# Causal mask as rows of the stacks, V projected in the slots of two key groups, normalised x on ScalarE in the projection phase

## The chip, the cores and the metric

The kernel runs on one core of one Trainium2 chip. The metric is the device time of one execution in microseconds (us). Its engines are named as in the profile: PE (TensorE), PEld (its weight loads), DVE (VectorE), ACT (ScalarE), POOL (GpSimd) and SP (SyncE, which here only issues transfers).

## What is computed

One layer of a language model over 16 sequences of 256 tokens, width 512. The middle part, attention, is the one that the change touches:

```python
h = _L0_tok_ref(x, ...)                       # embedding, projection, RMS norm
h = h + _L0_attn_ref(_layernorm(h), wq, wk, wv, wo)
h = h + _L0_ffn_ref(_layernorm(h), w_gate, w_up, w_down)

# attention: 32 query heads, 8 key heads, 16 wide; a key head serves 4 query heads
q = (x @ wq.T) ; k = (x @ wk.T) ; v = (x @ wv.T)
q, k = _apply_rope(q, cos, sin), _apply_rope(k, cos, sin)
attn = einsum('bhqd,bhkd->bhqk', q, k) * SCALE
attn = where(causal, -inf, attn)              # causal: key after query
out = einsum('bhqk,bhkd->bhqd', softmax(attn), v)
return out @ wo.T
```

## The kernel before

The program has three stages, one after the other: `embed_stage`, `attend_stage`, `ffn_stage`. Only the middle one changes. It treats one sequence at a time. Each engine runs its own program, written as a function `it(i, c, n)` per engine; `schedule` calls it for i = 0 to 17, so PE's it(i) stands beside ACT's it(i), and semaphores alone tie them. The order inside each engine is the order of the code. Iteration i works on four sequences at once:

- `project(i+1)`: PE makes Q and K of sequence i+1 in three units (u = 0, 1 and 2) and, ahead of unit 2, V (`project_values`, into a bank of the transposed scores). ACT copies each unit out of PSUM (`a_qe`, L719) and V (`a_vst`, L716).
- The rotary embedding of sequence i+1: DVE swaps pairs (`swap_pairs`), POOL multiplies (`cosine`, L536, and `sine`, L629), DVE adds (`rotated`). The result is split into three bf16 parts (`parts`; ACT's `part`, POOL's `rest`, L540; the last `rest` of a sequence comes after POOL's seventh `causal`).
- SP writes the parts to memory (`out_parts`) and, once all three have landed, reads them back as **stacks** (`in_stacks`): for each of six combinations of parts 16 rows of Q and of K, in two halves of four key heads each. One bf16 product over 96 such rows gives an fp32-like score. Then SP loads `hb`, the rows of a later sequence (`load_h`, L557).
- `scores(i, g)` for each of the 8 key heads g ("groups"): PE adds the mask by a product with an identity (`a_mask`, `a_idb`), then the products Q by K. DVE takes row maxima (`maxima`). They go to three more rows of the Q stack (`stack_maxima`, three transfers on ACT's queue).
- `scores_t(i-1, g)`: transposed scores of the sequence before, less the maximum, into three banks (L896, L898), `exps` on ACT (L733), causal zeros on POOL (`causal`, L643), `values` on PE (L910, L912), g two behind. `scores_t(g)` writes the banks that `exps(g-1)` reads, so the two take turns.
- `out_project(i-2)` on PE, residual and statistics on DVE.
- `normed(i+2)`: DVE normalises x of sequence i+2 from `hb` into `xn` behind groups 4 and 6, for `turn_x(i+2)` on PE at the iteration's end.

The loads of `hb` run like this: SP's it(i) ends with `load_h(i + 3)`; DVE's it(i) reads sequence i+2, so what it(i) reads has been issued by SP's it(i-1), behind the stacks of sequence i:

```python
                if has(i, 0, B - 3):
                    sp.wait_ge(xn_set, QT * (i + 3))
                    load_h(i + 3)
```

Of the kernel before, what the change touches and what calls it, by code (L numbers as in the profile page):

```python
# [39 lines left out]
MROWS = 3  # L40
RMS_EPS, LN_EPS, Q_EPS = 1e-6, 1e-5, 1e-5
# [407 lines left out]
def attend_stage(nc, h_d, cos_d, sin_d, mask_d, pick_d, wq_d, wgq, wuq, idf, stat1, pq_d, pk_d, h2_d, mvs, stage, hb):  # L449
# [7 lines left out]
    with ExitStack() as ctx:  # L457
# [10 lines left out]
        maskf, mask = sb("a_maskf", [P, P], F32), sb("a_mask", [P, P], BF16)  # L468
        idb = sb("a_idb", [P, P], BF16)
# [11 lines left out]
        K = sb("a_K", [P, 2, G, S], BF16)  # L481
# [6 lines left out]
        dsum, rden = sb("a_dsum", [P, S], F32), sb("a_rden", [P, S], F32)  # L488
        spr = sb("a_spr", [P, 2, S], F32)
# [6 lines left out]
        whi_set, wlo_set, const_set = sem("a_whi_set"), sem("a_wlo_set"), sem("a_const_set")  # L496
        h_in = sem("a_h_in")
        xn_set, xT_ps, xhi_set, xlo_set = (sem(n) for n in ("a_xn_set", "a_xT_ps", "a_xhi_set", "a_xlo_set"))
        proj_ps, qe_set, vst_set, v_set = sem("a_proj_ps"), sem("a_qe_set"), sem("a_vst_set"), sem("a_v_set")
# [14 lines left out]
        held = sem("a_held")  # L514
# [33 lines left out]
        def _(sp):  # L548
            sp.dma_start(cos[:, :], cos_d).then_inc(c_in, 16)
            sp.dma_start(sin[:, :], sin_d).then_inc(c_in, 16)  # L550
            sp.dma_start(maskf[:, :], mask_d).then_inc(c_in, 16)
# [16 lines left out]
            def in_stacks(i, c, b):  # L568
# [3 lines left out]
                for stack, d, w in ((Q, pq_d, REP), (K, pk_d, 1)):  # L572
                    src = d[c].rearrange("a (g d) t n -> a d g (t n)", d=HD)[:, :, half, :]
                    dst = stack[:, c, b * w * G // 2:(b + 1) * w * G // 2, :].rearrange("p (g t) n -> p g (t n)", t=w)
                    for r, a in enumerate(Q_PART if stack is Q else K_PART):
                        sp.dma_start(dst[r * HD:(r + 1) * HD], src[a]).then_inc(stack_in[c][b], 16)

            def start():
                sp.wait_ge(xn_set, QT)
                load_h(1)  # L580
                sp.wait_ge(xn_set, 2 * QT)
# [3 lines left out]
                in_stacks(0, 0, 1)  # L585
                for n, w in enumerate((wgq, wuq)):
# [31 lines left out]
        def _(pool):  # L618
# [45 lines left out]
            def start():  # L664
                pool.memset(V[:, :, :, :, :].rearrange("p c q g d -> p (c q g d)"), 1.0).then_inc(ones_set, 1)
                pool.wait_ge(ones_set, 1)
                pool.memset(K[KROWS:KROWS + MROWS, :, :, :].rearrange("p c g s -> p (c g s)"), 1.0).then_inc(ones_set, 1)
                pool.wait_ge(ones_set, 2)
                pool.wait_ge(c_in, 64)
# [34 lines left out]
        def _(act):  # L704
# [4 lines left out]
            def project(i):  # L709

                for u, (t0, n) in enumerate(UNIT):
                    if u == NU - 1:
                        act.wait_ge(proj_ps, (NU + 1) * i + NU)
                        if not (isinstance(i, int) and i == 0):
                            act.wait_ge(v_set, 2 * i)
                        act.activation(vst[:, :, :, :, :].rearrange("p q a g d -> p (q a g d)"), bank(TB + 2), ACT.Copy)\  # L716
                            .then_inc(vst_set, 1)
                    act.wait_ge(proj_ps, (NU + 1) * i + (u + 1 if u < NU - 1 else NU + 1))
                    act.activation(qe[:, t0:t0 + n, :].rearrange("p t s -> p (t s)"),  # L719
                                   bank(SB + u)[:, 0:n * S], ACT.Copy).then_inc(qe_set, 1)  # L720

# [41 lines left out]

            def stack_maxima(i, c):
# [4 lines left out]
            def start():  # L769
# [735 lines left out]
```

## Time and profile before

| | us |
|---|---|
| time before, median of 3 runs | 1414.08 (1411.45 to 1416.73) |
| the profiled execution, its own time | 1414.18 |
| its span in the trace | 1412.4 |
| PE busy | 1283.6 (91% of the span) |
| DVE busy | 1060.3 (75%) |
| ACT busy | 700.7 (50%) |
| POOL busy | 539.0 (38%) |
| attention stage, about | 343 to 1039 |

Busy shares are of the whole span, over three stages with different limits. What the change is worth is read in the attention stage alone, iteration by iteration. Times in a timeline count from the start of the span. "Idle before" names what ended the engine's wait.

### The profile page before, as it was taken

The numbers are of one execution on the slowest core, as the hardware profiler recorded it, in microseconds if no ns is written. First come the engines' busy times: TensorE is split into PE (matmuls) and PEld (weight loads), VectorE is DVE, ScalarE is ACT, GpSimd is POOL, SyncE is SP. The second block draws the span as 40 slices with busy tenths as digits, with TensorE's granted clock in tenths as the row PEclk, the third lists the DMA queues.
The fourth block names the chain that finished last, engine by engine and source line by source line (L and its number), as shares of the span: only waits on it lengthen the run. The fifth ranks groups of instructions, "written<-read, shape, count | busy, mean of one in ns | idle before, by whom it ended". The sixth has DMA issues, their size and how long they took to land. (4 is left out here: it accounts for less than half of the span.)

```text
span 1412.4 us, 26435 instructions
## 1 busy us (share of the span) xinstructions
PE 1283.6 (91%) x8672; PEld 858.5 (61%) x8672; DVE 1060.3 (75%) x2008; ACT 700.7 (50%) x1016; POOL 539.0 (38%) x686
## 2 busy tenths in 40 slices
PE   5999999996788999999999999998649999999997
PEld 4887878885665666777777776665323444444442
DVE  4566575775558788988898888887458888888884
ACT  3523233222316566555555555564426666666664
POOL 6344333311436776666666666773300000000000
PEclk9999999998769999999999999999879999999999
DMA  7647565423494555666666665553044555555553
GB/s 255 223 141 242 121 223 137 148 93 133 97 221 75 102 121 118 119 114 118 130 130 130 109 111 113 117 106 65 34 146 109 134 138 130 134 143 128 127 126 97
DMA packets 187305, 185.64 MB, mean 131 GB/s; under 512 B 98672, under 2 KB 132720, under 8 KB 185712
## 3 DMA queue, kind: packets, MB, share of 16 engines
q1 hardware_dynamic: 176736, 156.87, 47.1%
q0 software_dynamic: 7680, 25.17, 6.7%
q10 hardware_dynamic: 2832, 2.89, 0.9%
q8 instruction: 30, 0.49, 0.1%
q14 instruction: 27, 0.22, 0.1%
HBM read 115.92 MB, written 47.19 MB: 115 GB/s over the span
## 5 line engine op out<-in xcount | busy, mean ns | idle before, releaser
L733 ACT ACTIVATE stage<-a_ps 128x1536 f32<-128x1536 f32 x128 | 185.7, 1451 | 74.7 <-PE a_ps L898 74.7
L643 POOL TENSOR_SCALAR_AFFINE_SELECT stage<-stage 128x512 f32<-128x512 f32 x256 | 159.2, 645 | 59.4 <-ACT stage L733 56.0
L1005 DVE TENSOR_REDUCE a_mx<-a_ps 128x4 f32<-128x1024 f32 x128 | 156.1, 1220 | 5.1 <-PE a_ps L880 5.1
L1311 PE MATMUL f_psA<-wgq,f_xq 128*128 128x512 bf16 x512 | 133.8, 384 | 24.4 <-DMA f_xq<-f_xb 12.6
L1290 ACT ACTIVATE f_th<-f_psA,f_sc 128x512 f32<-128x512 f32 x128 | 87.0, 680 | 93.4 <-PE f_psA L1311 93.2
L1311 PE MATMUL f_psA<-wuq,f_xq 128*128 128x512 bf16 x512 | 133.1, 383 | 0.0
L1367 DVE SCALAR_TENSOR_TENSOR f_hh<-f_th,f_psA 128x512 f32<-128x512 f32 x128 | 87.5, 683 | 54.7 <-ACT f_th L1290 52.8
L1323 PE MATMUL f_psD<-f_wdq,f_hq 128*128 128x512 bf16 x512 | 117.2, 382 | 6.4 <-DMA f_hq<-f_hs 6.3
L1002 DVE TENSOR_REDUCE a_mx<-a_ps 128x4 f32<-128x512 f32 x128 | 87.9, 687 | 35.5 <-PE a_ps L871 35.5
L253 PE MATMUL e_psY<-e_whi,e_xhi 128*128 128x512 f32 x384 | 107.2, 402 | 7.3 <-DVE e_xlo L366 7.3
L285 ACT ACTIVATE e_sq<-e_y 128x512 f32<-128x512 f32 x32 | 20.2, 632 | 185.3 <-DVE e_y L371 185.3
L366 DVE TENSOR_TENSOR e_xlo<-e_psT,e_xhi 128x512 fp32r<-128x512 f32 x96 | 60.4, 684 | 60.0 <-ACT e_xhi L274 60.0
L1311 PEld LDWEIGHTS f_psA<-wgq,f_xq 128*128 128x128 bf16 x512 | 46.9, 98 | 96.1 <-DVE f_hh L1367 24.5
L896 PE MATMUL a_ps<-a_Q,a_K 99*128 99x512 bf16 x256 | 78.7, 389 | 29.2 <-ACT stage L733 24.1
L253 PE MATMUL e_psY<-e_wlo,e_xhi 128*128 128x512 f32 x384 | 103.8, 392 | 0.0
L253 PE MATMUL e_psY<-e_whi,e_xlo 128*128 128x512 f32 x384 | 103.2, 391 | 0.0
L536 POOL TENSOR_TENSOR a_rot<-a_qe,a_cos 128x512 f32<-128x512 f32 (+1 forms) x45 | 55.4, 1231 | 124.4 <-ACT a_qe L719 124.4
L880 PE MATMUL a_ps<-a_K,a_Q 96*128 96x256 bf16 x512 | 96.3, 282 | 0.0
L1323 PEld LDWEIGHTS f_psD<-f_wdq,f_hq 128*128 128x128 bf16 x512 | 50.1, 98 | 68.6 <-issue 7.9
L1311 PEld LDWEIGHTS f_psA<-wuq,f_xq 128*128 128x128 bf16 x512 | 50.5, 99 | 61.7 <-issue 2.2
L1267 ACT ACTIVATE f_h<-f_hh,f_sc 128x1024 f16<-128x1024 f32 x64 | 73.0, 1142 | 28.7 <-DVE f_sc L1416 28.7
L910 PE MATMUL a_ps<-stage,a_V 128*32 128x256 f32 x1024 | 85.3, 395 | 1.4 <-POOL stage L643 1.4
(160 smaller groups left out, 2864.0 us busy)
## 6 DMA issues: line engine op xcount, KB each, us to landing
a_Q<-pq_scratch SPq DMA_DIRECT2D x192, 128.0 KB, 5.5
e_raw<-in_w_ffn SPq DMA_DIRECT2D x12, 1024.0 KB, 7.8
pq_scratch<-a_parts SPq DMA_DIRECT2D x32, 384.0 KB, 2.6
h_scratch<-e_h SPq DMA_DIRECT2D x32, 256.0 KB, 2.4
hb<-h_scratch SPq DMA_DIRECT2D x16, 512.0 KB, 5.8
stage<-h_scratch SPq DMA_DIRECT2D x16, 512.0 KB, 7.2
h_scratch<-stage SPq DMA_DIRECT2D x16, 512.0 KB, 6.5
f_hb<-h_scratch SPq DMA_DIRECT2D x32, 256.0 KB, 2.8
```

Source lines behind the costliest of these rows:

```text
L253: m = pe.matmul(psY[:, u % 2, :], a[:, u % 2, k, :], w[:, k, :], start=(n == 0 and k == 0), stop=(n == 2 and k == KC - 1))
L643: pool.affine_select(out=v, in_=v, compare_op=ALU.is_ge, fill=0.0, base=0, pattern=[[0, REP], [1, P]], channel_multiplier=-1).then_inc(cau ...
L733: act.activation(PR[:, g % 3, :], bank(TB, 3), ACT.Exp, scale=HD ** -0.5).then_inc(exp_set, 1)
L880: m = pe.matmul(bb[:, j, :], Q[0:KROWS, c, REP * g + 2 * b + j, P:2 * P], K[0:KROWS, c, g, :], start=False, stop=True, skip_group_check=True)
L896: pe.matmul(bank(TB + b), K[0:R, c, g, 0:P], Q[0:R, c, REP * g + 2 * b:REP * g + 2 * b + 2, :], start=True, stop=True)
L910: pe.matmul(o, V[:, c, 0, g, :], PR[:, g % 3, j * S:(j + 1) * S], start=True, stop=False, tile_position=(0, 32 * j), skip_group_check=True)
L1002: dve.reduce_max(mx[:, 0, REP * g:REP * (g + 1)], bank(SB).rearrange("p (h k) -> p h k", h=REP), axis=AX.X)\
L1005: dve.reduce_max(mx[:, 1, REP * g:REP * (g + 1)], bank(SB + 1, 2).rearrange("p (h k) -> p h k", h=REP), axis=AX.X)\
L1290: act.activation(th[:, n % 2, :], psA[:, GB + n % 2, :], ACT.Tanh, scale=sc[:, u, TG:TG + 1]).then_inc(th_set, 1)
L1311: m = pe.matmul(psA[:, b + n % 2, :], xq[:, u, k, :], w[:, k, n * D:(n + 1) * D], start=(k == 0), stop=(k == KD - 1))
L1323: m = pe.matmul(psD[:, :], hq[:, s, k, :], wdq[:, k, :], start=(k == 0), stop=(k == KF - 1))
L1367: dve.scalar_tensor_tensor(hh[:, u % 2, n * D:(n + 1) * D], th[:, n % 2, :], 1.0, psA[:, UB + n % 2, :], ALU.add, ALU.mult).then_inc(hh_se ...
```

## The change

1. **Mask.** The causal mask becomes 26 more rows of the stacks (Q rows and K rows with fixed values, `fixed_rows`, loaded once per buffer). A score product now runs over 125 rows, and the mask products go. The rows of the maxima lie between, so `in_stacks` sets them to zero each time (`zero_d`). The K stack gets 128 more columns, a second copy of its first 128 keys, with its own transfer for each of the six combinations.
2. **V.** `project_values(i+1, q)` moves from the projection to behind `scores(i, q)`, q = 0 and 1, and writes a bank of the value products. Its copy out of PSUM (`raw_values`) moves to behind `exps(2)`.
3. **Normalised x.** `normed(i+2)` moves from DVE to ACT, behind the copies of units 0 and 1. SP's order stays as it was.
4. Small things: the copy of the statistics goes to ACT (`spreads`), the reciprocal is taken in place, four iterations instead of two are written out ahead of the loop.

```diff
@@ schedule
-            for i in range(2):
+            for i in range(4):
                 it(i, i % 2, i // 2)
-            with eng.Fori(0, (last - 1) // 2) as pair:
+            with eng.Fori(1, (last - 1) // 2) as pair:
@@ SP, in_stacks
-                for stack, d, w in ((Q, pq_d, REP), (K, pk_d, 1)):
...
-                    for r, a in enumerate(Q_PART if stack is Q else K_PART):
-                        sp.dma_start(dst[r * HD:(r + 1) * HD], src[a]).then_inc(stack_in[c][b], 16)
+                sp.dma_start(Q[KROWS:KROWS + MROWS, c, heads, :], zero_d).then_inc(stack_in[c][b], 16)
+                for r, a in enumerate(Q_PART):
+                    sp.dma_start(Q[r * HD:(r + 1) * HD, c, heads, :].rearrange("p (g t) n -> p g (t n)", t=REP), q[a])\
+                        .then_inc(stack_in[c][b], 16)
+                for r, a in enumerate(K_PART):
+                    rows = slice(r * HD, (r + 1) * HD)
+                    sp.dma_start(K[rows, c, half, 0:S], k[a]).then_inc(stack_in[c][b], 16)
+                    sp.dma_start(K[rows, c, half, S:KCOLS], k[a, :, :, 0:P]).then_inc(stack_in[c][b], 16)
+
+            def fixed_rows(c):
+
+                sp.dma_start(K[KROWS:ROWS, c, :, :].rearrange("p g n -> p (g n)"), k_rows_d).then_inc(rows_in[c], 16)
+                sp.dma_start(Q[KROWS + MROWS:ROWS, c, :, :].rearrange("p h n -> p (h n)"), q_rows_d).then_inc(rows_in[c], 16)
@@ ACT, project
                 for u, (t0, n) in enumerate(UNIT):
...
                     act.activation(qe[:, t0:t0 + n, :].rearrange("p t s -> p (t s)"),
                                    bank(SB + u)[:, 0:n * S], ACT.Copy).then_inc(qe_set, 1)
+                    if u < QT and has(i, 1, B - 1):
+                        normed(i + 1, u)
@@ ACT, new functions
+            def normed(i, q):
+                if q == 0:
+                    act.wait_ge(h_in, 16 * i)
+                    act.wait_ge(xT_ps, i)
+                    act.sem_inc(held, 1)
+                r, m = (stat1[:, k, bass.ds(QT * i + q, 1)] for k in range(2))
+                act.activation(xn[:, q, :], hb[:, q, :], ACT.Identity, bias=m, scale=r).then_inc(xn_set, 1)
+
+            def spreads(i):
+                act.wait_ge(mv_set, i + 1)
+                act.sem_inc(held, 1)
+                act.activation(mvs[:, bass.ds(QT * i, QT), :], mv[:, :, :], ACT.Copy).then_inc(mvs_set, 1)
@@ PE, scores
-                mk = mask[:, :].rearrange("p (o k) -> p o k", o=1)
-                pe.matmul(bank(SB), idb[:, :], mk.to_broadcast([P, REP, P]), start=True, stop=False, skip_group_check=True)
                 for j in range(REP):
-                    m = pe.matmul(bank(SB)[:, j * P:(j + 1) * P], Q[0:KROWS, c, REP * g + j, 0:P],
-                                  K[0:KROWS, c, g, 0:P], start=False, stop=True, skip_group_check=True)
+                    m = pe.matmul(bank(SB)[:, j * P:(j + 1) * P], Q[0:ROWS, c, REP * g + j, 0:P],
+                                  K[0:ROWS, c, g, 0:P], start=True, stop=True, skip_group_check=True)
@@ PE, it
                     if has(i, 0, B):
                         scores(i, c, n, g)
+                    if has(i, 0, B - 1) and g < QT:
+                        project_values(i + 1, g)
@@ DVE, it
-                    if has(i, 0, B - 2) and g in (4, 6):
-                        q = (g - 4) // 2
-                        if q == 0:
-                            dve.wait_ge(h_in, 16 * (i + 2))
-                            dve.wait_ge(xT_ps, i + 2)
-                        normed(i + 2, q)
```

How the change moves instructions is shown at three places of the repeated loop body.

SP, from the writing of the last parts to the load of `hb`, before:

```order
L565 DMA pk_scratch<-a_parts 128x3x256 [waits a_p2_set]
...
L576 DMA a_Q<-pq_scratch 16x4x1024 [waits a_parts_out]
L576 DMA a_Q<-pq_scratch 16x4x1024 x5
L576 DMA a_K<-pk_scratch 16x4x256 x6
L576 DMA a_Q<-pq_scratch 16x4x1024 [waits a_t_ps]
...
L557 ISA [waits a_xn_set]
L557 DMA hb<-h_scratch 128x2x512
```

The same place of the changed kernel (the pair L580, L581 comes six times in each half):

```order
L564 DMA pk_scratch<-a_parts 128x3x256 [waits a_p2_set]
...
L574 DMA a_Q<-in_zero 3x4096 [waits a_parts_out]
L576 DMA a_Q<-pq_scratch 16x4x1024 x6
L580 DMA a_K<-pk_scratch 16x4x256
L581 DMA a_K<-pk_scratch 16x4x128
...
L574 DMA a_Q<-in_zero 3x4096 [waits a_t_ps]
...
L556 ISA [waits a_xn_set]
L556 DMA hb<-h_scratch 128x2x512
```

A half has 19 transfers instead of 12, so 38 instead of 24 stand between the parts and the load of `hb`, which keeps its place behind them.

ACT, the projection phase of the loop body up to the first exponential, before:

```order
L719 ACTIVATE a_qe<-a_ps 128x512 [waits a_proj_ps]
L718 REGISTER_ALU
L719 ACTIVATE a_qe<-a_ps 128x512 [waits a_proj_ps]
...
L716 ACTIVATE a_vst<-a_ps 128x512 [waits a_v_set]
L718 REGISTER_ALU
L719 ACTIVATE a_qe<-a_ps 128x256 [waits a_proj_ps]
```

The same place of the changed kernel:

```order
L723 ACTIVATE a_qe<-a_ps 128x512 [waits a_proj_ps]
L779 ISA
L783 ISA [waits a_h_in,a_xT_ps]
L783 ACTIVATE a_xn<-hb,stat 128x512
L722 REGISTER_ALU
L723 ACTIVATE a_qe<-a_ps 128x512 [waits a_proj_ps]
L783 ISA
L783 ACTIVATE a_xn<-hb,stat 128x512
L722 REGISTER_ALU
L723 ACTIVATE a_qe<-a_ps 128x256 [waits a_proj_ps]
```

Between the copies of units 0 and 1 there is now a wait for the load of `hb` (`a_h_in`), and the copy of V has gone.

PE, the first group of the loop body, before (`a_wv` is V's weight):

```order
L849 MATMUL a_ps<-a_wv,a_xhi 128x256 x4
L852 MATMUL a_ps<-a_wv,a_xlo 128x128 x4
...
L898 MATMUL a_ps<-a_Q,a_K 128x512
...
L869 MATMUL a_ps<-a_mask,a_idb 128x512 [waits a_qe_set]
L871 MATMUL a_ps<-a_K,a_Q 128x128 x4
L878 MATMUL a_ps<-a_mask,a_idb 128x2x128
L880 MATMUL a_ps<-a_K,a_Q 128x256 x2
```

The same place of the changed kernel:

```order
L925 MATMUL a_ps<-a_Q,a_K 128x512
...
L903 MATMUL a_ps<-a_K,a_Q 128x128 [waits a_qe_set]
L903 MATMUL a_ps<-a_K,a_Q 128x128 x3
L909 MATMUL a_ps<-a_K,a_Q 128x256 x4
L877 ISA [waits a_vst_set]
L880 MATMUL a_ps<-a_wv,a_xhi 128x256 [waits a_den_set]
L880 MATMUL a_ps<-a_wv,a_xhi 128x256 x3
L883 MATMUL a_ps<-a_wv,a_xlo 128x128 x4
```

The mask products have gone, and half of V's products stands behind the scores; the wait for all three copies of the projection (`a_qe_set`) is still ahead of the first score.

## Rows read from the trace of the kernel before

**Rows 1.** Windows: us, busy by engine, PEclk, DMA share, GB/s

```profile
577.74:598.76 21.02, 20.01 (x209) 12.03 (x209) 19.52 (x28) 16.00 (x20) 19.05 (x26) 1.00 0.33 113
569.95:608.41 38.46, 37.45 (x352) 27.13 (x351) 34.54 (x59) 22.07 (x31) 26.39 (x35) 1.00 0.61 118
877.60:916.06 38.46, 37.45 (x352) 27.13 (x351) 34.53 (x58) 22.07 (x31) 26.39 (x35) 1.00 0.61 118
```

**Rows 2.** Timeline of PE, one iteration: start, us, what [idle before <-releaser]

```profile
575.60 0.63 PE L849 MATMUL a_ps<-a_wv,a_xhi 128*128 128x256 f32 x4
...
577.39 0.68 PE L838 MATMUL a_ps<-a_xhi,a_whi 128*128 128x256 f32 x4
...
578.85 0.61 PE L896 MATMUL a_ps<-a_Q,a_K 99*128 99x512 bf16 x2
...
581.30 0.61 PE L896 MATMUL a_ps<-a_Q,a_K 99*128 99x512 bf16 x2 [0.52 <-ACT stage L733]
...
581.96 0.38 PE L869 MATMUL a_ps<-a_mask,a_idb 128*128 128x512 bf16 x1
582.17 0.39 PE L871 MATMUL a_ps<-a_K,a_Q 96*128 96x128 bf16 x4
...
597.09 0.59 PE L896 MATMUL a_ps<-a_Q,a_K 99*128 99x512 bf16 x2
```

**Rows 3.** Timeline of ACT, the same iteration's projection

```profile
574.03 0.63 ACT L754 ACTIVATE a_aohi<-a_un 128x512 fp32r<-128x512 f32 x1 [1.07 <-DVE a_un L1030]
...
575.80 0.60 ACT L719 ACTIVATE a_qe<-a_ps 128x512 f32<-128x512 f32 x1 [0.65 <-PE a_ps L838]
...
579.05 0.38 ACT L719 ACTIVATE a_qe<-a_ps 128x256 f32<-128x256 f32 x1 [0.78 <-PE a_ps L838]
579.79 1.45 ACT L733 ACTIVATE stage<-a_ps 128x1536 f32<-128x1536 f32 x1 [0.36 <-PE a_ps L898]
```

**Rows 4.** Timeline of POOL, seventh group and last part

```profile
596.89 1.22 POOL L643 TENSOR_SCALAR_AFFINE_SELECT stage<-stage 128x512 f32<-128x512 f32 x2 [0.32 <-ACT stage L733]
598.08 0.68 POOL L540 TENSOR_TENSOR a_parts<-a_rot,a_parts 128x256 bf16<-128x256 f32 x1
```

**Rows 5.** Timeline of SP's queue: start, us, issues

```profile
598.78 0.36 SPq L565 DMA_DIRECT2D pk_scratch<-a_parts  x1
600.83 2.66 SPq L576 DMA_DIRECT2D a_Q<-pq_scratch  x6
603.53 2.79 SPq L576 DMA_DIRECT2D a_K<-pk_scratch  x6
...
612.65 0.40 SPq L557 DMA_DIRECT2D hb<-h_scratch  x1
```

**Rows 6.** DMA issues in 348:350: count, KB, us to landing

```profile
hb<-h_scratch SPq DMA_DIRECT2D x1, 512.0 KB, 3.6
```

**Rows 7.** The same in 609:620

```profile
hb<-h_scratch SPq DMA_DIRECT2D x1, 512.0 KB, 6.5
```

**Rows 8.** The same in 412:425

```profile
hb<-h_scratch SPq DMA_DIRECT2D x1, 512.0 KB, 7.7
```

**Rows 9.** The same in 609.5:611

```profile
a_K<-pk_scratch SPq DMA_DIRECT2D x3, 32.0 KB, 7.4
```

**Rows 10.** The same in 611:612.5

```profile
a_K<-pk_scratch SPq DMA_DIRECT2D x3, 32.0 KB, 6.6
```

**Rows 11.** Timeline of SP's queue in iteration 1

```profile
415.93 0.43 SPq L557 DMA_DIRECT2D hb<-h_scratch  x1
```

**Rows 12.** Timeline of ACT in iteration 1, unit 1

```profile
420.55 0.60 ACT L719 ACTIVATE a_qe<-a_ps 128x512 f32<-128x512 f32 x1 [2.23 <-PE a_ps L838]
```

**Rows 13.** Timeline of PE in iteration 16, after a long wait

```profile
995.54 1.03 PE L896 MATMUL a_ps<-a_Q,a_K 99*128 99x512 bf16 x2 [5.13 <-ACT stage L733]
...
998.54 1.04 PE L896 MATMUL a_ps<-a_Q,a_K 99*128 99x512 bf16 x2 [1.54 <-ACT stage L733]
```

**Rows 14.** Window within it, columns as in rows 1

```profile
998.00:999.00 1.00, 0.46 (x2) 0.19 (x3) 0.00 (x0) 0.48 (x1) 0.35 (x1) 0.50 0.00 0
```

More of the change, by code:

```diff
@@ L797, in it @@
                             part(i + 1, g - 3, 1)
+                    if has(i, 3, B + 2) and g == 1:
+                        spreads(i - 3)
+                    if has(i, 0, B - 1) and g == 2:
+                        raw_values(i + 1)
                     if has(i, 1, B + 1) and g >= 3 and g % 2:
@@ L905, in values @@
                     pe.wait_ge(v_set, 2 * (i + 1))
+                if g == 2 and has(i, 0, B - 2):
+                    pe.wait_ge(vst_set, i + 3)
                 if g % 2 == 0:
@@ L938, in start @@
                 project(0)
-                pe.wait_ge(const_set, 2)
-                pe.wait_ge(ones_set, 2)
+                pe.wait_ge(wlo_set, 3)
+                for q in range(QT):
+                    project_values(0, q)
+                pe.wait_ge(ones_set, 1)
                 turn_x(1)
@@ L1055, in statistics @@
                 link(m)
+                if not (isinstance(i, int) and i == 0):
+                    dve.wait_ge(mvs_set, i)
                 for q in range(QT):
@@ L1442, in build_program @@
         mvs = sb("mvs", [P, NT, 2], F32)
-        attend_stage(nc, h_d, a["cos"], a["sin"], a["mask"], a["pick"], wq_d, wgq, wuq, idf, stat1,
+        attend_stage(nc, h_d, a["cos"], a["sin"], *(a[n].bitcast(BF16) for n in ("q_rows", "k_rows", "zero")), a["pick"], wq_d, wgq, wuq, idf, stat1,
                      pq_d, pk_d, h2_d, mvs, stage, hb)
@@ L1472, in shape_constants, with causal_rows @@
     pick = np.stack([half == 0, half == 1] + [(half == o) & lone[t] for o in range(2) for t in range(4)], axis=1)
-    return cos, sin, mask, pick.astype(np.float32)
+    return cos, sin, pick.astype(np.float32)
+def causal_rows():
+    first = CAUSAL * np.arange(CROWS)[:, None]
+    inside = np.arange(P)[None, :] - first
+    step = 25.0 * np.clip(inside, 0, CAUSAL - 1)
+    q = np.where(inside < 0, 2.0 ** 74, np.where(inside < CAUSAL, 2.0 ** (49.0 - step), 0.0))
+    k = np.where((inside >= 0) & (inside < CAUSAL), 2.0 ** (step - 50.0), 0.0)
+    q_rows = np.tile(np.concatenate([-q, -q], axis=1), (1, NH))
+    k_rows = np.concatenate([k, k, np.zeros_like(k)], axis=1)
+    k_rows = np.tile(np.concatenate([np.ones((MROWS, KCOLS)), k_rows]), (1, NKV))
+    zero = np.zeros((MROWS, NH // 2 * S))
+    return [np.ascontiguousarray(v.astype(np.float32)).view(np.uint16)[:, 1::2] for v in (q_rows, k_rows, zero)]
 def kernel(x, L0_tok_unigram_table, L0_tok_ngram_table, L0_tok_W, L0_tok_b, L0_tok_norm_w, L0_attn_wq,
@@ L1491 @@
     w_ffn = np.concatenate([np.asarray(L0_ffn_w_gate).T, np.asarray(L0_ffn_w_up).T, down])
-    cos, sin, mask, pick = shape_constants()
+    cos, sin, pick = shape_constants()
+    q_rows, k_rows, zero = causal_rows()
     arrays = dict(ids=ids, uni=L0_tok_unigram_table, ngram=L0_tok_ngram_table, W=L0_tok_W, b=L0_tok_b,
```

111 lines of the change are left out of this document (54 added, 57 removed).

## The prediction

> **What bounds the kernel now.** I read the page first: PE is the busiest engine over the whole span, but the change touches the attention stage alone, so the stage has to be read by itself. The windows of single iterations come next [rows 1]. Iteration 5 (569.95 to 608.41) and iteration 13 (877.60 to 916.06) both last 38.46 us, and PE is busy for 37.45 of them, DVE for 34.54, POOL for 26.39 and ACT for 22.07. The iterations between them repeat to the hundredth; PE sets the pace. PE's timeline then shows where even PE waits: in the first groups, 0.52 us for an exponential [rows 2]. Scores and exponential take turns over three banks, one turn is 581.30 - 578.85 = 2.45 us, and no PE work can be saved below that. Last I read SP's queue, because the change adds to it and nothing there is counted as busy [rows 5]: the last parts are issued at 598.78, the stacks from 600.83, and the load of `hb` at 612.65, which is 4.2 us after PE has begun the next iteration. It lands 6.5 us later, at 619.1 [rows 7]. Today nobody minds: DVE reads it behind group 4.
>
> **What is removed.** V's products leave the projection: 577.39 - 575.60 = 1.79 us of PE [rows 2]; they return in groups 0 and 1, where the mask's going and the 0.52 us wait make room (0.90 us each). The mask costs 582.17 - 581.96 = 0.21 us for 512 columns, and as much again for the two halves: 0.42 us a group. Of that only what lies above the turn of 2.45 us is won: the seven turns from 578.85 to 597.09 took 18.24 us [rows 2] and would take 17.15, so 1.09, and 0.42 in the last group. If nothing new waited, an iteration would take 38.46 - 1.79 - 1.09 - 0.42 = 35.2 us. DVE loses two normalisations and a copy; it is not what PE waits for, so I cost that at nothing. The exact zero rows, the 125 rows instead of 96 and the longer K change no product's column count: nothing either.
>
> **What is added: a loop.** SP now issues 38 transfers instead of 24 between the parts and `hb`, and ACT must have `hb` before it may copy unit 1 of the projection. Behind that copy stand, on ACT, the other normalisation, the copy of unit 2 and the exponentials; on PE, the first score (it waits for all three copies); on POOL, which needs unit 1, the rotation and all parts, without which SP cannot go on to the stacks and the next `hb`. So the time from one landing of `hb` to the next is a closed chain, and its length is the new iteration:
>
> (a) Landing to the end of unit 1's copy: a normalisation of 128x512 at ACT's 0.63 us for such a tile and the copy of 0.60 [rows 3]: 1.3 us with the registers between.
>
> (b) Unit 1's copy to the last part. Today 576.40 to 598.76 is 22.4 us [rows 3, 4]. At least it is POOL's own work: 19.05 of these 21.02 us it is busy [rows 1], so 19.4. But PE will have stood idle. Counted from unit 1's copy, PE ends an iteration at about 30, its projection and first transposed scores 7.9 later, and may go on only one microsecond after the next such copy, some 9 us of idling. After a wait of 5.13 us [rows 13] the trace shows PEclk 0.50 [rows 14], the 1.2 GHz level, and a turn of 998.54 - 995.54 = 3.00 instead of 2.45 us [rows 13]. So: unit 2's copy ends at +1.1; scores of group 0, 1536 columns at 1.2 GHz, 1.3; half of V at that clock 1.8; transposed scores to the exponential 3.00 - 1.51 = 1.5; exponential 1.45: `exps(1)` ends at +7.1. Five more turns of 2.45, `exps(6)` ends at +19.4 to +19.6; zeros and last part 598.76 - 596.89 = 1.9 [rows 4]. That makes 21.5 us. With four turns at 3.00 and slow products further on, 23.8. I take 21.5.
>
> (c) Last part to first stack issue: 600.83 - 598.76 = 2.1 us [rows 4, 5].
>
> (d) 38 issues: six of Q take 603.53 - 600.83 = 2.70, one of K 2.79 / 6 = 0.465, a zero row as much as a Q. Twice (0.45 + 2.70 + 12 x 0.465) = 17.5; today's 24 took 11.8, 0.49 each [rows 5], which would make 18.7. I take 17.6.
>
> (e) Issue of `hb` to landing: 3.6 with an empty queue [rows 6], 6.5 today behind the stacks [rows 7]. The queue has time to empty while the many small copies are issued, so nearer the first: 4.0.
>
> Sum 1.3 + 21.5 + 2.1 + 17.6 + 4.0 = **46.5 us an iteration** instead of 38.46. The bounds: 1.3 + 19.4 + 2.1 + 17.5 + 3.6 = 43.9 and 1.3 + 23.8 + 2.1 + 18.7 + 6.5 = 52.4; I think 49.5 a realistic upper end, since the long landing belongs to a full queue.
>
> A K copy of 32 KB lands 7.4 us after its issue in one stretch and 6.6 in the next [rows 9, 10]: three copies were issued in 1.4 us and 0.8 was made up, so one takes the DMA engines (1.4 - 0.8) / 3 = 0.2 us, less than the 0.465 that SP needs to issue it. That is why (d) goes by SP's issues. The Trainium skill ("DMA: Bandwidth & Descriptors", Bandwidth) says that transfers under 64 KB are dominated by descriptors and lists 0.95 us for 64 KB and 0.68 us for 4 KB. By that rule the 32 KB copy would take over 0.7 us; the trace disagrees. Of the new 16 KB copies no row speaks, and by the rule, an estimate, twelve of them would cost 8 us and make the sum about 51 us an iteration.
>
> **The sum.** The first `hb` that can be late is the one of iteration 1. Its issue today, 415.93 [rows 11], moves by 14 more issues for each of two sequences, 2 x 6.5, and two for the fixed rows of the second buffer, 1.0: 429.9. It takes 7.7 to land today, behind 4 MB of other weights [rows 8], 4 with little in front; I take 435.9, and unit 1's copy ends at 437.2. Today that is 420.55 + 0.60 = 421.2 [rows 12]: 16.0 later. Twelve turns of the loop follow up to iteration 13: 12 x 46.5 = 558.0. Today the same copy of iteration 13 ends at 576.40 + 8 x 38.46 = 884.1, which is 462.9 after 421.2: 95.1 later. Iteration 13 from there on is quicker by 1.5 (its groups), iteration 14, which normalises nothing, by 3.3, iteration 15 by about 1. So 16.0 + 95.1 - 5.8 = +105. The profiled execution's own time was 1414.18, level with the median of 1414.08: **1519 us**. Each microsecond of the loop is 12 us of the result: 1488 at 43.9, 1555 at 49.5.
>
> **Rivals.** Within 0.5% is about what a measurement of this kernel cannot tell from no change.
>
> Faster, 1368 us: `hb` is there in time. Then 14 iterations save 3.3 us each. The point from which this decides is the end of unit 0's copy, some 5 us after PE has begun its iteration. Today's issue, 4.2 us after it, with the shortest landing of 3.6 already misses that by 3 us; against it also stand 14 more issues, 6.5 us. Only if I read the index of the load wrongly by one iteration does it hold. Chance 0.07.
>
> Late, but no closed loop, about 1450 us: some link has slack that I don't see, so that an iteration comes out midway between 35.2 and 46.5, at 41 us, 13 x 2.5 us more than today. Against it: every link waits for the one ahead of it in program order. Chance 0.06.
>
> The small copies cost the DMA engines as much as large ones, 1580 us: today's 24 copies begin at 600.83 and the last lands at about 612.2 + 6.6 = 618.8; less the 3.6 us of an empty queue that is 14.4 us, 0.6 each. At 0.6 for each of 38 it is 22.8 instead of 17.6 us, 51.7 us an iteration. It decides from 0.46 us a copy on, where the DMA engines overtake SP. For it: nothing in the rows is as small as these; this is also what the skill's rule comes to. Against it: [rows 9, 10]. Chance 0.07.
>
> The forecast, 43.9 to 49.5 us an iteration: 0.80. With the parts of the rivals that lie next to it, the range is 1475 to 1558. Faster 0.07, the same 0.01, slower 0.92.
>
> **What would show it.** In the trace of the changed kernel: iterations of equal length near 46.5 us from iteration 2 to 13; before ACT's first normalisation an idle time of about 8 us put down to the transfer of `hb`; PE idle just as long before its first score, PEclk 0.5 behind it for 4 to 7 us; POOL idle between its `sine` of unit 0 and its `cosine` of unit 1; 38 issues in about 17.6 us. If the exponentials still stand in line 35 us apart and `hb` lands before unit 0's copy ends, the forecast is wrong from (a) on. If the loop is right and the time is not, (b) and (d) are the terms to look at: they hold 39 of the 46.5 us.

## The result and the profile after

The changed kernel takes **1539.59 us** (median of 6 runs, 1537.29 to 1550.47); the kernel before, on the same chip, 1416.37 (6 runs, 1411.45 to 1419.18). The ratio is 1.0886, with a 95% interval of 1.0862 to 1.091: 8.9% slower, 123 us. The forecast was 1519 us in a range of 1475 to 1558. The profiled execution is the slowest of the six, 1550.47 us.

The page of the kernel after. A group of instructions has its busy time and the mean of one in ns, then the idle time ahead of it and what ended most of that:

```profile
PE 1266.3 (82%) x8288; PEld 838.3 (54%) x8288; DVE 1023.5 (66%) x1964; ACT 715.1 (46%) x1058; POOL 533.4 (34%) x685
...
L903 PE MATMUL a_ps<-a_K,a_Q 125*128 125x128 bf16 x512 | 57.3, 242 | 172.1 <-ACT a_qe L723 157.8
...
L783 ACT ACTIVATE a_xn<-hb,stat 128x512 f32<-128x512 f32 x28 | 22.6, 807 | 165.7 <-DMA hb<-h_scratch 165.7
```

It is not more work: PE has 17 us less than before, DVE 37 and POOL 6, and ACT, which took over the normalisations, 14 more at 46% of the span. What is new is waiting: ACT stands 165.7 us in front of its 28 normalisations, for `hb`, and PE 157.8 us in front of the scores, for ACT's copies. The windows of two iterations, against [rows 1], each cut from one copy of unit 1 to the next:

```profile
core 0: us, PE busy (x) PEld busy (x) DVE busy (x) ACT busy (x) POOL busy (x), PEclk, DMA share, GB/s
640.58:688.64 48.06, 36.99 (x326) 26.32 (x326) 32.34 (x55) 22.05 (x33) 26.40 (x35) 0.86 0.48 94
...
836.40:884.50 48.10, 36.96 (x327) 26.30 (x326) 32.32 (x55) 23.05 (x34) 26.29 (x36) 0.85 0.62 100
```

48.1 us where there were 38.46, with PE idle for 11 of them. One turn of the loop, on each engine in it. ACT's timeline (start, duration, then in brackets the idle time ahead and what ended it), against [rows 3]:

```profile
639.28 0.81 ACT L783 ACTIVATE a_xn<-hb,stat 128x512 f32<-128x512 f32 x1 [13.26 <-DMA hb<-h_scratch]
640.00 0.58 ACT L723 ACTIVATE a_qe<-a_ps 128x512 f32<-128x512 f32 x1
640.48 0.80 ACT L783 ACTIVATE a_xn<-hb,stat 128x512 f32<-128x512 f32 x1
641.18 0.37 ACT L723 ACTIVATE a_qe<-a_ps 128x256 f32<-128x256 f32 x1
641.45 1.44 ACT L746 ACTIVATE stage<-a_ps 128x1536 f32<-128x1536 f32 x1
...
688.35 0.81 ACT L783 ACTIVATE a_xn<-hb,stat 128x512 f32<-128x512 f32 x1 [12.25 <-DMA hb<-h_scratch]
```

POOL's, against [rows 4]: the wait for unit 1's copy, and the last part.

```profile
640.65 1.27 POOL L536 TENSOR_TENSOR a_rot<-a_qe,a_cos 128x512 f32<-128x512 f32 x1 [12.01 <-ACT a_qe L723]
...
661.32 0.67 POOL L540 TENSOR_TENSOR a_parts<-a_rot,a_parts 128x256 bf16<-128x256 f32 x1
```

SP's, against [rows 5]: last part out, zero rows and Q of the first half, the same of the second, and the load of `hb`.

```profile
662.02 0.36 SPq L564 DMA_DIRECT2D pk_scratch<-a_parts  x1
664.08 0.29 SPq L574 DMA_DIRECT2D a_Q<-in_zero  x1
664.43 4.05 SPq L576 DMA_DIRECT2D a_Q<-pq_scratch  x6
...
674.42 0.27 SPq L574 DMA_DIRECT2D a_Q<-in_zero  x1
674.73 2.65 SPq L576 DMA_DIRECT2D a_Q<-pq_scratch  x6
...
683.86 0.41 SPq L556 DMA_DIRECT2D hb<-h_scratch  x1
```

PE's, against [rows 2], and the granted clock in the window of its idle time and in three behind it:

```profile
641.61 0.61 PE L903 MATMUL a_ps<-a_K,a_Q 125*128 125x128 bf16 x4 [12.90 <-ACT a_qe L723]
```

```profile
633.00:641.60 8.60, 0.00 (x0) 0.00 (x0) 0.86 (x3) 2.32 (x5) 0.94 (x1) 0.53 0.73 209
641.60:645.60 4.00, 3.99 (x19) 3.16 (x20) 3.69 (x6) 1.81 (x2) 4.00 (x5) 0.50 0.01 2
645.60:649.60 4.00, 4.00 (x38) 2.77 (x37) 2.61 (x3) 2.85 (x4) 2.87 (x5) 0.81 0.00 0
649.60:654.60 5.00, 5.00 (x60) 2.70 (x61) 4.10 (x6) 4.88 (x8) 4.78 (x7) 1.00 0.01 3
```

The reader follows one `hb` round: it lands (639.28), unit 1 is copied (to 640.58), POOL works through to the last part (661.99), SP issues 38 stack transfers (664.08 to 683.86) and only then the next `hb`, which ACT starts on at 688.35. SP issues `hb` at 440.14 for the first time inside the loop and at 1016.06 twelve turns later, 47.99 us a turn.

### The profile page after: what moved, and what is told of

It is laid out like the page before. It is cut to its first block and busy times, and to the rows that moved or that the text cites. A ratio compares the mean times of both kernels' runs of the same rounds, so it can differ in the third digit from the quotient of the medians.

```text
span 1548.7 us, 25631 instructions
## 1 busy us (share of the span) xinstructions
PE 1266.3 (82%) x8288; PEld 838.3 (54%) x8288; DVE 1023.5 (66%) x1964; ACT 715.1 (46%) x1058; POOL 533.4 (34%) x685
## 5 line engine op out<-in xcount | busy, mean ns | idle before, releaser
L903 PE MATMUL a_ps<-a_K,a_Q 125*128 125x128 bf16 x512 | 57.3, 242 | 172.1 <-ACT a_qe L723 157.8
L1339 PE MATMUL f_psA<-wgq,f_xq 128*128 128x512 bf16 x512 | 133.7, 384 | 24.7 <-DMA f_xq<-f_xb 12.7
L903 PEld LDWEIGHTS a_ps<-a_K,a_Q 125*128 125x128 bf16 x512 | 35.0, 107 | 206.6 <-ACT a_qe L723 113.8
L923 PE MATMUL a_ps<-a_Q,a_K 99*128 99x512 bf16 x256 | 86.4, 423 | 15.9 <-ACT stage L746 11.1
L783 ACT ACTIVATE a_xn<-hb,stat 128x512 f32<-128x512 f32 x28 | 22.6, 807 | 165.7 <-DMA hb<-h_scratch 165.7
L909 PE MATMUL a_ps<-a_K,a_Q 125*128 125x256 bf16 x512 | 89.5, 305 | 5.4 <-DVE a_mx L1038 5.4
```

What stands on the lines that cost most here:

```text
L903: m = pe.matmul(bank(SB)[:, j * P:(j + 1) * P], Q[0:ROWS, c, REP * g + j, 0:P], K[0:ROWS, c, g, 0:P], start=True, stop=True, skip_group_ch ...
L909: m = pe.matmul(bank(SB + 1, 2)[:, j * S:(j + 1) * S], Q[0:ROWS, c, REP * g + j, P:2 * P], K[0:ROWS, c, g, P:KCOLS], start=True, stop=True ...
L923: pe.matmul(bank(TB + b), K[0:R, c, g, 0:P], Q[0:R, c, REP * g + 2 * b:REP * g + 2 * b + 2, :], start=True, stop=True)
L1339: m = pe.matmul(psA[:, b + n % 2, :], xq[:, u, k, :], w[:, k, n * D:(n + 1) * D], start=(k == 0), stop=(k == KD - 1))
```

## The experiments

Two theories stood at the start. **L**, the closed loop: everything between the landing of `hb` and the next load of `hb` is paid in full in each of twelve turns. **R**, the rival: the new waits are only symptoms, and the time is lost to the number or the smallness of the transfers, or to ACT and PE, which got more to do at the iteration's start. A third, **W**, grew out of the first runs. "Spacing" below is the mean distance of SP's issues of `hb` inside the stage, the length of an iteration: 38.39 us in the kernel before (459.42 to 881.70, eleven).

**Load first.** Only the place of the load in SP's program is changed.

```diff
+                if has(i, 0, B - 3):
+                    sp.wait_ge(xn_set, QT * (i + 3))
+                    load_h(i + 3)
                 if has(i, 0, B - 1):
                     out_parts(i + 1, 1 - c)
...
-                if has(i, 0, B - 3):
-                    sp.wait_ge(xn_set, QT * (i + 3))
-                    load_h(i + 3)
```

> The changed kernel with one thing moved: SP issues the load of hb ahead of the parts and stacks of its iteration instead of behind them. All 38 stack transfers, V in groups 0 and 1 and the rows of the mask stay. Closed loop through hb: the load lands some 20 us before it is needed, ACT's wait for it is gone, an iteration falls from 48 to about 35.5 us, and the time is 1370 to 1390 us, faster than the kernel before. Stack transfers as the limit (38 issues and small copies, whoever waits for hb): still 46 us or more an iteration, over 1500 us. V in the groups and the low clock as the cost: still over 1480 us, with PEclk 0.5 at the start of each iteration.

Measured: 1392.89 us (1389.69 to 1396.15, 4 runs; before 1417.33), ratio 0.9836 (0.981 to 0.9861), spacing 35.62. All 38 transfers and all of ACT's and PE's new work are still there, and 147 us are gone: R falls. It is also faster than the kernel before, though 3 us above the range expected. PE's timeline, in iteration 1 and in a steady iteration, says where that went:

```profile
437.98 0.61 PE L903 MATMUL a_ps<-a_K,a_Q 125*128 125x128 bf16 x4 [17.45 <-DMA a_K<-pk_scratch]
...
616.76 0.39 PE L903 MATMUL a_ps<-a_K,a_Q 125*128 125x128 bf16 x4 [0.51 <-DMA a_K<-pk_scratch]
```

17.45 us once for the stacks of iteration 1, for which the kernel before had no wait. I come back to it below. In a steady iteration PE also has a wait that the kernel before has nowhere between 470 and 900 us: 0.73 us for the row maxima, which are DVE's work.

```profile
655.46 0.61 PE L909 MATMUL a_ps<-a_K,a_Q 125*128 125x256 bf16 x4 [0.73 <-DVE a_mx L1038]
```

**Normalisation back on DVE**, the rest of the change and its late load kept.

```diff
-                    if u < QT and has(i, 1, B - 1):
-                        normed(i + 1, u)
...
+                    if has(i, 0, B - 2) and g in (4, 6):
+                        q = (g - 4) // 2
+                        if q == 0:
+                            dve.wait_ge(h_in, 16 * (i + 2))
+                            dve.wait_ge(xT_ps, i + 2)
+                        normed(i + 2, q)
```

> The changed kernel with part 3 undone: x is normalised on DVE behind groups 4 and 6 again, SP's order stays with hb behind 38 stack transfers. Closed loop: hb has 12 us more until it is needed and nothing ahead of the first score waits for it; about 35.5 to 36.5 us an iteration, 1375 to 1400 us. Stack transfers as the limit: over 1500 us, as in the changed kernel. V in the groups as the cost: over 1480 us.

Measured: 1401.05 us (1400.13 to 1403.07), 0.9891 (0.9875 to 0.9908), spacing 36.20, at the upper end of what was expected. The loop is cut at its other end, by the reader of `hb`, and the time falls as well: `hb` is as late as before, and nobody waits for it at the start of an iteration.

**The normalisation alone**, moved to ACT in the kernel before, with its 24 transfers (the lines that go from DVE are those that came back in the run above).

```diff
+                    if u < QT and has(i, 1, B - 1):
+                        normed(i + 1, u)
```

> The kernel before with part 3 alone: x normalised on ACT in the projection phase, SP's order as before; 24 stack transfers, mask products and V in the projection stay. Closed loop: 1.3 + about 23 (groups with mask products, the first at the low clock) + 2.1 + 11.8 + 5.5 to 6.5 = 43.7 to 44.7 us an iteration instead of 38.46, about 3 us later in iteration 1: 1416 + 3 + 12 x 5.7 = 1488 us, between 1475 and 1500. Stack transfers as the limit, or V in the groups as the cost: neither is touched, so no slower than 1420 us.

Measured: 1486.94 us (1486.06 to 1489.09), 1.0498 (1.0481 to 1.0516), spacing 44.25. Moving the two normalisations of an iteration closes the loop by itself, with the price worked out for it.

**The mask rows alone**: V projected in the projection and copied out of PSUM there, x on DVE, otherwise the changed kernel (the small things of part 4 included).

> Part 1 alone (mask as rows, 38 stack transfers, with the small things of part 4): x on DVE behind groups 4 and 6, V in the projection. Closed loop: there is none, the turns of scores and exponential fall from 2.67 to 2.45 us; 38.46 - 1.09 - 0.42 = 37.0 us an iteration and a start some 3 us later: 1416 + 3 - 14 x 1.5 = 1398 us, 1390 to 1405. Stack transfers as the limit: the first score of each iteration waits for the stacks, slower than 1440 us.

Measured: 1415.53 us (1412.79 to 1421.0), 0.9984 (0.997 to 0.9998): a miss. Yet the spacing is 37.34, a microsecond less than before, which over eleven iterations should show. PE's timeline has the answer in iteration 1:

```profile
440.12 0.61 PE L898 MATMUL a_ps<-a_K,a_Q 125*128 125x128 bf16 x4 [14.06 <-DMA a_K<-pk_scratch]
```

**Theory W.** SP's start issues the stacks of iteration 0, then the weights `wgq` and `wuq` (2 MB each), and `it(0)` then the parts of iteration 1. Before, the weights went out at 387.93 and the parts at 395.47; in the changed kernel, with 14 more transfers ahead, the weights go at 393.84 and the parts at 396.27, right behind them. Times from issue to landing, in the stretch 395 to 400, before and after:

```profile
pq_scratch<-a_parts SPq DMA_DIRECT2D x2, 384.0 KB, 7.1
```

```profile
pq_scratch<-a_parts SPq DMA_DIRECT2D x1, 384.0 KB, 14.8
```

SP itself is held up too. Its issues of the two Q parts and of the K part, in the changed kernel:

```profile
396.27 12.84 SPq L564 DMA_DIRECT2D pq_scratch<-a_parts  x2
409.16 4.06 SPq L564 DMA_DIRECT2D pk_scratch<-a_parts  x1
```

Three issues fill 16.95 us; in the kernel before each of them took 0.36 or 0.37 us and the last was out 2.0 us after the first had begun.

So the 14 transfers cost a second time, once: they push the weights in front of the parts. Three runs test it.

```diff
                 fixed_rows(1)
-                for n, w in enumerate((wgq, wuq)):
-                    sp.dma_start(w[:, :, :], wq_d[n * D:(n + 1) * D, :]...).then_inc(gu_in, 16)
...
                         in_stacks(i + 1, 1 - c, b)
+                if isinstance(i, int) and i == 0:
+                    for m, w in enumerate((wgq, wuq)):
+                        sp.dma_start(w[:, :, :], wq_d[m * D:(m + 1) * D, :]...).then_inc(gu_in, 16)
```

> The kernel with the load of h ahead of the parts, and the loads of wgq and wuq (2 MB each) moved from ahead of iteration 0's parts to behind its stacks. Theory W, a second cost of the change, paid once: the added transfers and the later parts put the parts of iteration 1 behind 4 MB on their queue (in the run with only the load moved TensorE waited 17.45 us at 437.98 for K's stack, where the kernel before had no such wait in its iteration 1): TensorE finds its stacks, and the time falls by 15 to 17 us, from 1392.9 to about 1377 (1372 to 1382), with iterations of 35.6 us as before. Rival: the parts are late by themselves (rotation work that starts late, not the queue), or the weights stand in front of something else just as long: 1388 to 1395.

Measured: 1378.23 us (1374.64 to 1381.69, 5 runs; before 1416.92), 0.972 (0.9698 to 0.9742), spacing 35.55. 14.7 us less than with the load first alone, and the spacing unchanged: a gain paid once, as W has it. What is left of the wait:

```profile
424.84 0.61 PE L904 MATMUL a_ps<-a_K,a_Q 125*128 125x128 bf16 x4 [3.47 <-DMA a_K<-pk_scratch]
```

> The kernel with the mask rows alone (V in the projection, x on VectorE), which stood at 1415.5 us, with the loads of wgq and wuq behind the stacks of iteration 0. Theory W: its iterations were already 37.46 us instead of 38.42, and the 14.06 us for which TensorE waited for K's stack at 440.12 hid that; without the wait 1402 us (1398 to 1406). Rival, that the mask rows bring nothing: 1412 to 1418.

Measured: 1407.33 us (1404.76 to 1409.36), 0.9927 (0.991 to 0.9944). The mask rows do bring something, 8.2 us came back of the 13.5 expected, and the time is just above the range. The rest is a wait that the edit itself made: here `hb` is loaded last, so behind the weights, and lands 14.5 us after its issue at 431.10. DVE waits for it in the score loop, and PE then waits 3.65 us for DVE's maxima (at 446.86).

```profile
445.58 0.62 DVE L1006 TENSOR_SCALAR a_xn<-hb,stat 128x512 f32<-128x512 f32 x1 [4.99 <-DMA hb<-h_scratch]
```

> The changed kernel as it is (h loaded last), with the loads of wgq and wuq moved behind the first load of h in iteration 0. Theory W: the first closing of the loop comes earlier by what the parts of iteration 1 lost behind 4 MB, its turns stay at 48.06 us: 14 to 17 us less, 1524 us (1520 to 1528). Rival: the parts of iteration 1 are not what starts the loop, 1536 to 1542.

For this run the weights stand behind the load of `hb` in `it(0)`, not ahead of it. Measured: 1528.96 us (1524.69 to 1533.33, 4 runs; before 1417.76), 1.0792 (1.076 to 1.0823). The first `hb` goes out at 428.62 instead of 440.14, 11.5 us earlier, and the median falls by 10.6: less than the 14 to 17 expected and outside the range given, since the load of `hb` does not move by the whole of PE's wait, but in the place foretold.

**V back in the projection**, on top of the fastest kernel so far. Its copy out of PSUM goes back with it.

```diff
                     if u == NU - 1:
+                        for q in range(QT):
+                            project_values(i, q)
...
-                    if has(i, 0, B - 1) and g < QT:
-                        project_values(i + 1, g)
```

> As the run with load first and weights later, but V is projected ahead of the last unit of the projection again, into bank 5. Tells what moving V is worth. My prediction had 0.4 us an iteration for it (one wait for ACT's copies): 5 to 7 us more than the run with V moved, 1380 to 1386. Rival, that the move only shifts work: within 2 us of it; rival, that its slots cost the score loop time: 3 to 10 us less.

Measured: 1395.21 us (1390.7 to 1398.08), 0.9837 (0.9815 to 0.9859), spacing 36.78. 17.0 us more than with V moved, 1.23 an iteration. The expectation misquotes the prediction, which had 1.79 us an iteration for V's leaving the projection (0.4 is its term for the mask in the last group); against 1.79 the move brings two thirds, against the 5 to 7 us on record three times as much. With the mask's products gone, PE would stand still in the first two groups for the exponential; this is PE in iteration 2 of that kernel:

```profile
466.19 0.60 PE L923 MATMUL a_ps<-a_Q,a_K 99*128 99x512 bf16 x2 [0.82 <-ACT stage L749]
468.56 0.60 PE L923 MATMUL a_ps<-a_Q,a_K 99*128 99x512 bf16 x2 [0.88 <-ACT stage L749]
```

V's products fill these 1.70 us (1.92 in later iterations): with V moved, one wait of 0.19 us an iteration is left for the exponential. Against the 1.79 us forecast, 0.56 is missing; the trace has one new wait that would cover it, the 0.73 us for DVE's maxima, which the kernel with V in the projection has nowhere. That the two parts help each other is a reading of these waits; V moved without the mask rows was never run.

**The normalisation alone, with the load first.**

> The kernel before with normalised x on ScalarE in the projection (which alone, with h loaded last, gave 1486.9 us), and the load of h ahead of the parts. Tells what that part of the change is worth when h is in time. Theory: it takes two operations of 0.63 us from VectorE in the score loop and puts them where ScalarE waits: as between the runs with and without it of the whole change, 8 us less than the kernel before, 1409 us (1404 to 1413). Rival, ScalarE now delays the copies of the projection by as much: 1414 to 1420. Rival, the load is still late: above 1425.

Measured: 1418.52 us (1414.5 to 1422.28, 10 runs; before 1417.76), 1.0004 (0.999 to 1.0018), spacing 38.48. The loop is open, and 69 of the 70 us that this part had cost are gone. But of the 8 us that I expected as its gain none is there: DVE's relief is worth nothing where PE has the mask's products to do. Between 470 and 900 us PE waits for DVE not once in this kernel, nor in the kernel before. In the kernel without the mask's products it does: with the normalisation on DVE 0.73 and 0.33 to 0.34 us an iteration, with it on ACT 0.73 alone. There the relief is worth 8.2 us (1401.05 with the normalisation on DVE and the load late, 1392.89 on ACT with the load first), though the place of the load differs too, and with it PE's one wait in iteration 1 (13.33 us against 17.45).

**Fewer transfers**, first with the load first and the weights later. The third block of K's keys is written to the scratch once more, and each rank's K then comes in by one transfer of 48 KB instead of one of 32 and one of 16.

```diff
+                    if u == NU - 1:
+                        sp.dma_start(pk_d[c, :, :, 0, S:KCOLS]..., parts[:, :, t0, 0:P]).then_inc(parts_out, 16)
...
-                    sp.dma_start(K[rows, c, half, 0:S], k[a]).then_inc(stack_in[c][b], 16)
-                    sp.dma_start(K[rows, c, half, S:KCOLS], k[a, :, :, 0:P]).then_inc(stack_in[c][b], 16)
+                    sp.dma_start(K[rows, c, half, :], k[a]).then_inc(stack_in[c][b], 16)
```

> As the run with load first and weights later, but the third block of K's keys is written to the scratch once (one more issue an iteration), so that each rank's K rows come in by one transfer of 384 columns: 27 issues an iteration for 38. With the load of h in time the extra transfers are hidden, so the theory of the closed loop says nothing or little (the 0.5 us for which scores wait for the stack in some iterations): 0 to 5 us less than the run without it, 1370 to 1380. Rival, that the small transfers cost every iteration also when the load is early: 11 x 0.47 = 5.2 us an iteration, 1315.

Measured: **1372.14 us** (1367.49 to 1373.46), 0.968 (0.9662 to 0.9699), spacing 35.35: 6.1 us less, the fastest kernel of the study. The transfers are hidden but for the waits at the scores: PE waits 7.6 us in all for K's stack in this stage without the edit (3.47 of it in iteration 1, 2.48 at the end), and 1.0 with it. The same edit in the changed kernel as it is:

> The changed kernel as it is (h loaded last), with the third block of K's keys written once to the scratch (one issue more ahead of the stacks) and K's rows brought in by one transfer a rank: 27 issues between the parts and the load of h for 38. Theory L, the closed loop: every issue ahead of the load costs its 0.47 us in each iteration, so 11 x 0.47 = 5.2 us less, of which some 0.4 us goes back for the added issue: iterations of 43.2 us instead of 48.06, and over 12 turns and the first load 1539.6 - 63 = 1477 us (1468 to 1487). Rival, bandwidth: the bytes of the stacks set when h lands, and they stay the same: 1530 to 1542. In the kernel with the load first the same edit brought 6 us in all.

Measured: 1504.33 us (1502.96 to 1510.53), 1.0605 (1.0587 to 1.0622). 35 us less instead of 63: L has the direction and half the size. The turns in SP's and ACT's timelines show why. Means over twelve turns:

| | changed kernel | fewer transfers |
|---|---|---|
| spacing | 47.99 | 44.94 |
| first stack issue to issue of `hb` | 18.48 | 12.70 |
| issue of `hb` to its landing | 4.52 | 7.04 |
| issue of `hb` to ACT's start on it | 4.76 | 7.28 |

SP is 5.8 us quicker, as counted, and `hb` lands 2.5 us later. The bytes of the stacks are the same and now stand closer together in the queue ahead of it, so a part of the rival (bandwidth) was right. The DMA engines show it. Each window runs from 2 us behind the first stack issue to the landing of `hb`, first in two turns of the changed kernel, then in one with fewer transfers (the last two columns are the DMA share and GB/s):

```profile
666.08:688.08 22.00, 12.71 (x85) 11.10 (x83) 11.66 (x25) 2.25 (x5) 4.24 (x7) 0.84 0.84 139
857.13:878.21 21.08, 12.72 (x85) 11.11 (x83) 11.66 (x25) 2.26 (x5) 4.26 (x7) 0.86 1.15 138
```

```profile
605.74:623.80 18.06, 12.27 (x83) 10.76 (x81) 11.45 (x25) 1.80 (x4) 3.82 (x5) 0.97 1.10 167
```

With fewer transfers the engines are at a share of 1.0 or more nearly throughout, so quicker issues only lengthen the queue. In the changed kernel the early turns have pauses (0.84 in this one), most of the later ones hardly any (1.15). Bytes a second are not the limit: the stacks move at some 140 GB/s, while in 617:619 and 619:621 of the kernel before, as `hb` lands, the same share of 1.04 goes with 344 and 405 GB/s. One turn of the kernel with fewer transfers, on SP and on ACT:

```profile
603.74 0.28 SPq L577 DMA_DIRECT2D a_Q<-in_zero  x1
604.06 2.67 SPq L579 DMA_DIRECT2D a_Q<-pq_scratch  x6
606.77 3.02 SPq L583 DMA_DIRECT2D a_K<-pk_scratch  x6
...
618.05 0.41 SPq L556 DMA_DIRECT2D hb<-h_scratch  x1
```

```profile
624.09 0.81 ACT L785 ACTIVATE a_xn<-hb,stat 128x512 f32<-128x512 f32 x1 [8.77 <-DMA hb<-h_scratch]
```

**The load between the two halves**, the changed kernel otherwise.

```diff
                         in_stacks(i + 1, 1 - c, b)
+                    if b == 0 and has(i, 0, B - 3):
+                        sp.wait_ge(xn_set, QT * (i + 3))
+                        load_h(i + 3)
```

> The changed kernel with the load of h between the two halves of the stacks, where 19 transfers stand ahead of it instead of 38; everything else is as in the changed kernel. Theory L, the closed loop: the load goes out 9.4 us earlier in a turn (at 674.4 instead of 683.86 in the iteration shown), and the loop with it: 48.06 - 9.4 = 38.6 us an iteration, up to 1.5 us more where h lands as slowly as in the run with fewer transfers (6.0 us for 4.5), still above the 35.6 us of the kernel with the load first, so the loop still sets the time: 1539.6 - 12 x 9.4 = 1427 us (1415 to 1445), and issues of the load 38.6 to 40.1 us apart. Rival: the load is in time there, iterations of 35.6 to 36 us, 1393 to 1398. Rival, bandwidth: h and the second half share the DMA engines and h lands no earlier, above 1480.

Measured: 1427.65 us (1422.09 to 1428.38; before 1416.92), 1.0078 (1.0056 to 1.01), spacing 38.02: the time that L gives (38.6 to 40.1 us between the loads were expected). Position decides: with 38 transfers ahead of the load 1539.6 us, with 19 of them 1427.7, with none 1392.9, and no transfer was added or taken. ACT's timeline in this kernel still shows the wait in every turn, now a short one of 1.8 to 5.6 us:

```profile
597.57 0.81 ACT L783 ACTIVATE a_xn<-hb,stat 128x512 f32<-128x512 f32 x1 [4.19 <-DMA hb<-h_scratch]
...
635.97 0.81 ACT L783 ACTIVATE a_xn<-hb,stat 128x512 f32<-128x512 f32 x1 [2.55 <-DMA hb<-h_scratch]
```

## Why the prediction was right, and by how much it was off

The mechanism is the one forecast, and it is shown: the loop closes with one part of the change alone, opens when either end is cut, and its length follows the place of the load. Not all of the sum is as sound: what the transfers cost, (d) and (e), was priced by SP's issues alone, and there the DMA engines had a say.

(a) Landing to unit 1's copy: 1.3 us forecast. From ACT's start 640.58 - 639.28 = 1.30, and ACT starts 0.24 us behind the landing in the mean: 1.54.

(b) Copy to last part: 21.5 forecast, 21.3 in the mean, and by the steps given: clock 0.50, the 1.2 GHz level, for four microseconds behind the wait, then 0.81, then full; `exps(1)` ends at 647.54, 6.96 behind the copy where I had 7.1. My idle time of 9 us for PE was too short (12.90), and so was the 8 us for ACT (10.2 to 13.3). It changed nothing here: the clock behind the wait was at its lower level, as after the 5.13 us of [rows 13, 14].

(c) 2.1 forecast, 2.26 in the mean.

(d) 38 issues: 17.6 forecast. The last seven turns have 17.6 to 18.0; the first five 19.2 to 19.8. SP is not slower there throughout: in each of the five a single issue takes 1.2 to 2.0 us instead of 0.43 (a Q of 1.80 at 664.80, a K of 1.93 at 622.45), and a few K issues 0.6 to 1.0. The mean is 18.48, 0.9 over. This is one of the mis-sized terms of the loop; why single issues are held up in those turns I did not find.

(e) Landing: 4.0 forecast, 4.52 in the mean, 0.5 over (4.76 to ACT's start). I had put it near the empty queue's 3.6 [rows 6]. In the first six turns it is 4.1 to 4.4. In most of the later ones, where SP is quicker and the DMA engines have hardly a pause, it is 4.4 to 5.2, and in the run with fewer transfers 5.1 to 8.7.

[rows 9, 10] were read for more than they show. They are K copies of the second half, where a copy comes to 0.2 us of the DMA engines. The K copies of the first half, issued in 603.5:605 and 605:606.3 of the kernel before, say otherwise:

```profile
a_K<-pk_scratch SPq DMA_DIRECT2D x4, 32.0 KB, 5.8
```

```profile
a_K<-pk_scratch SPq DMA_DIRECT2D x3, 32.0 KB, 6.5
```

The windows' middles lie 1.4 us apart and the landing time grows by 0.7: by the prediction's own working 0.7 us for one of three copies, more than SP's 0.465.

Sum 46.5 forecast, 48.0 found: twelve turns, 18 us. The **start** is the other part: I had the first late copy end at 437.2; it ended at 445.4. The working added SP's issues, but not that the parts of iteration 1 themselves would stand behind the 4 MB: 8 us. (The issue came 10.2 us late, at 440.14 for 429.9, and the landing, 3.8 us for 6.0, gave 2.2 of it back; with the weights moved away the issue came at 428.62.) 18 + 8 = 26 brings 1519 to 1545; the profiled execution took 1550.5. The traced execution is the slowest of six, 11 us above their median, so the turns of the median are probably shorter than the 47.99 us read here. The traced execution with the weights later has turns of 47.2 us. Whether that is such a spread or the edit itself no run tells apart.

The hit is not luck: the errors did not cancel. All terms but (b) came out above the forecast, and the range was wide enough for it.

The rivals: "late, but no loop" (1450) and "in time" (1368) did not happen. The in-time case, priced at 35.2 us an iteration, was then made by moving the load: 35.62 and 35.55. The third rival, that small copies cost the DMA engines 0.6 us each, had 51.7 us a turn; it was 48.0. But its mechanism was in part at work. Worked out much as there, from the first stack issue to the landing of `hb` (23.0 us in the mean) less 3.6, a copy comes to 0.51 us, above the 0.46 from which that rival was to decide; with fewer transfers (19.7 us) it is 0.62 for each of 26. SP's issues and the DMA engines were both near the limit, and the sum by SP alone was 1.4 us short of the 23.0. The Trainium skill's rule on transfers under 64 KB ("DMA: Bandwidth & Descriptors", Bandwidth), by which I had estimated about 51, gave too long a turn here, but "the trace disagrees", as the prediction has it, holds for [rows 9, 10] alone and not for the first half's copies.

Where nothing waits, the change brings 38.39 - 35.62 = 2.8 us an iteration, forecast 3.3. The mask rows, with the small things of part 4, bring 1.05 of it alone (38.39 to 37.34; forecast 1.5), V 1.14 on top (37.34 to 36.20; forecast 1.8), and the normalisation, costed at nothing, 0.6 once the other two are in (36.20 to 35.62, the place of the load differing) but nothing without them (38.48). The prediction took DVE to be "not what PE waits for"; with the change in, and the load first, it waits for DVE's maxima 0.73 us an iteration, which would by itself cover the 0.5 that is missing.

## What to carry to other kernels

When a load's reader is moved forward in the iteration, write down the whole circle from its landing to the next issue of the same load, on every queue, and compare it with the iteration: if it is longer, it is the new iteration, and every microsecond in it counts once a turn. Price the transfers in it twice, by the engine that issues them and by the DMA engines that move them: saving 5.8 us of issues gave 3.0 us a turn here. The repair need not be to undo the change; it can be to move the load ahead of the transfers that nobody waits for yet. Here three lines turned 8.9% slower into 1.6% faster, and moving two weight loads and merging small transfers made it 3.2%. And look at the first iterations by themselves: bulk loads issued "while there is time" change their place against the critical ones as soon as anything is added to the queue.

## What the runs showed of the hardware

SP needs the same 0.46 to 0.5 us to issue a K transfer of 48 KB (3.02 us for six) as one of 32 KB (2.79 for six [rows 5]) or of 16 KB: where nothing holds it up, the count of transfers sets its time. It can be held up: right behind 4 MB of weights three issues of 384, 384 and 192 KB took 5.46, 7.34 and 4.06 us, and in the first turns of the stage single stack issues took 1.2 to 2.0 us, so that a group of six Q issues came to 4.05 us (4.40 with fewer transfers) instead of 2.65. The cause of the latter stays open.

`hb`, 512 KB on the same queue, landed after 4.5 us behind 38 issues spread over 18.5 us, and after 7.0 behind almost the same bytes in 12.7 us, with the DMA engines at a share of 1.0 or more nearly all the time. Behind 4 MB of weights it took 14.5 us; SP had issued it half a microsecond after the second of them. K copies of one size, 32 KB, landed further and further behind their issues in the first half of the stacks (5.8, then 6.5 us) and less and less in the second (7.4, then 6.6 us); why the two halves differ no run shows.
